# Channel mixing read from the PSUM bank of the transposition, without GpSimd

### What does this kernel compute?

```python
x_prev = jnp.concatenate([jnp.zeros((B, 1, C)), x[:, :-1, :]], axis=1)
xr = mu_r * x + (1.0 - mu_r) * x_prev
xk = mu_k * x + (1.0 - mu_k) * x_prev
r = sigmoid(einsum('btc,dc->btd', xr, W_r))
k = einsum('btc,dc->btd', xk, W_k)
out = r * einsum('btc,dc->btd', square(relu(k)), W_v)
```

### Which lines change?

ScalarE still copies the transposed tokens to xT, but no longer marks the bank as emptied. VectorE waits for that copy, subtracts xT's shifted columns from the bank in place, and makes the four halves of XK and XR from the difference in the bank and xT in SBUF. The last mix marks the bank as emptied, and ffn_r waits for that mark. GpSimd has no step xT0. VectorE's chain semaphore has one more link in each half of the loop.

```diff
-            def xT0(p):
-                b, v = p.result("xT0")
-                pool.wait_ge(emptied[b], v)
-                pl.tensor_tensor(two(p.u, DIFF), xT[p.u][:, :, 1:T + 1], xT[p.u][:, :, 0:T], ALU.subtract)\
-                  .then_inc(at("diff_ready", p.g)[0], 1)
...
+            def turned(p):
+                b, v = p.result("xT0")
+                act.wait_ge(full[b], v)
+                ac.activation(xT[p.u][:, :, 1:T + 1], bank2(b), ACT.Copy).then_inc(at("x_turned", p.g)[0], 1)
...
-                      "probsT": copied("probsT", PT), "xT0": transposed("xT0"), "ffn_kr": ffn_kr,
+                      "probsT": copied("probsT", PT), "xT0": turned, "ffn_kr": ffn_kr,
...
             def xT0(p):
 
                 u = p.u
-                dve.wait_ge(*at("diff_ready", p.g))
-                for name, dst, done in (("mu_k", XK, "xk_ready"), ("mu_r", XR, "xr_ready")):
+                b, v = p.result("xT0")
+                dve.wait_ge(*at("x_turned", p.g))
+                chain_.link(p, vc.tensor_tensor(bank2(b), bank2(b), xT[u][:, :, 0:T], ALU.subtract))
+                for name, dst, done in (("mu_k", XK, at("xk_ready", p.g)[0]), ("mu_r", XR, emptied[b])):
                     for ft in range(FT):
-                        last = vc.scalar_tensor_tensor(out=two(u, dst)[:, ft, :], in0=two(u, DIFF)[:, ft, :],
+                        last = vc.scalar_tensor_tensor(out=two(u, dst)[:, ft, :], in0=bank2(b)[:, ft, :],
                                                        scalar=vcol(name, ft), in1=xT[u][:, ft, 0:T],
                                                        op0=ALU.mult, op1=ALU.add)
-                    last.then_inc(at(done, p.g)[0], 1)
+                    last.then_inc(done, 1)
...
             def ffn_kr(p):
                 pe.wait_ge(*at("xk_ready", p.g))
                 feature_major(free_bank(p, "ffn_kr", 0), "ffn_k", two(p.u, XK))
-                pe.wait_ge(*at("xr_ready", p.g))
+                wait_emptied(p, "xT0")
                 token_major(free_bank(p, "ffn_kr", 1), "ffn_r", tok(p.u, XR))
```

More of the change, by code:

```diff
@@ L304, in mk_vit_tower @@
         HTs, QK, VT, EX, PT, AT_ = 13, 15, 17, 18, 19, 20
-        DIFF, XR, XK, RELU, KSQ, TANH, GATED, MID = 21, 22, 23, 24, 25, 26, 27, 28
+        XR, XK, RELU, KSQ, TANH, GATED, MID = 22, 23, 24, 25, 26, 27, 28
         DX, XM, TMP, XF, XXX, ZT = 5, 6, (7, 4), 8, 13, 14
@@ L377, in mk_vit_tower @@
         for name, n in [("base_ready", 1), ("h_ready", 1), ("max_ready", 1),
-                        ("diff_ready", 1), ("xr_ready", 1), ("xk_ready", 1), ("ksq_ready", 1),
+                        ("x_turned", 1), ("xk_ready", 1), ("ksq_ready", 1),
                         ("xm_ready", 1), ("mixed", NMIX),
@@ L747, in mix_out @@
                 rstd_of(p, 4)
-            run(pool, {"norm0": norm0, "norm1": norm1, "base": base, "attn_out": attn_out, "xT0": xT0, "ffn_v": ffn_v,
+            run(pool, {"norm0": norm0, "norm1": norm1, "base": base, "attn_out": attn_out, "ffn_v": ffn_v,
                        "mixA": mix("mixA"), "mixB": mix("mixB"), "decay": decay, "values": values, "factors": factors,
@@ L1167, in _ @@
             dve.wait_ge(small_in, 16 * 10)
-            chain_ = Chain(dve, main_dve_chain, 2 * 30)
+            chain_ = Chain(dve, main_dve_chain, 2 * 31)
             def moments(p, n, x):
```

### What did one profiled run look like?

The page is one execution under the profiler, slowest core; times in us unless marked ns, Lnnn a source line. Parts: engine busy times, 40 slices in busy tenths (PEclk is TensorE's granted clock), DMA queues, the critical chain, the costliest instruction groups (busy, mean ns, idle before and its releaser), DMA issues.

```text
span 651.0 us, 12001 instructions
## 1 busy us (share of the span) xinstructions
PE 550.6 (85%) x4345; PEld 431.7 (66%) x4345; DVE 456.6 (70%) x969; ACT 272.2 (42%) x594; POOL 235.6 (36%) x327
## 2 busy tenths in 40 slices
PE   2627876498679999999999999999989999975897
PEld 2427863266556867677777767776878677854776
DVE  6899802237878885979497959785977697586642
ACT  5835362322553534354335424542554254223420
POOL 2088701324543343424334432542354324035000
PEclk9958996889889999999999999999999999987999
DMA  8802320101010001000100010000000000000000
GB/s 254 239 1 48 71 51 0 16 2 17 0 18 2 1 2 34 0 3 0 35 1 0 1 32 1 0 0 17 1 1 2 18 1 1 3 16 1 1 18 16
DMA packets 29908, 14.97 MB, mean 23 GB/s; under 512 B 18536, under 2 KB 28448, under 8 KB 29856
## 3 DMA queue, kind: packets, MB, share of 16 engines
q1 hardware_dynamic: 29856, 14.30, 8.6%
HBM read 10.11 MB, written 4.19 MB: 22 GB/s over the span
## 4 chain that ended last, share of the span: by engine, by line
PE 38%; DVE 33%; issue 14%; ACT 8%; POOL 4%; DMA 1%; DVEq 0%; SPq 0%; POOLq 0%; ACTq 0%
PE bank L1533 10%; PE bank L1525 10%; PE bank L1695 5%; DVE arena L1233 4%; PE bank L1517 3%; DVE arena L1276 2%; PE bank L1552 2%; DVE arena L1303 2%; ACT arena L867 2%; ACT arena L972 2%; PE bank L1605 2%; DVE arena L1295 2%; DVE arena L1104 2%; DVE bank L1103 2%; PE bank L1728 2%
## 5 line engine op out<-in xcount | busy, mean ns | idle before, releaser
L1525 PE MATMUL bank<-arena,weightsT 128*128 128x256 f32 x640 | 155.2, 394 | 5.8 <-DVE arena L1233 5.0
L1533 PE MATMUL bank<-weightsT,arena 128*128 128x256 f32 x576 | 137.3, 389 | 15.5 <-DVE arena L1337 7.9
L1525 PEld LDWEIGHTS bank<-arena,weightsT 128*128 128x128 f32 x640 | 121.3, 195 | 32.2 <-issue 7.7
L1533 PEld LDWEIGHTS bank<-weightsT,arena 128*128 128x128 f32 x576 | 109.6, 194 | 37.0 <-DVE arena L1233 10.1
L706 POOL TENSOR_TENSOR arena<-arena,xT 128x512 f32<-128x512 f32 x40 | 46.6, 1190 | 93.1 <-DVE arena L1276 93.1
L669 POOL TENSOR_SCALAR shift<-meanvar 128x2 f32<-128x2 f32 x40 | 7.7, 191 | 174.1 <-DVE meanvar L1177 159.7
L1337 DVE COPY_PREDICATED arena<-above,bank 128x256 f32<-128x256 int32 x128 | 46.2, 437 | 14.1 <-ACT arena L972 13.7
L1517 PE MATMUL bank<-ident,arena 128*128 128x128 f32 x224 | 36.2, 290 | 22.5 <-ACT arena L867 16.4
L1233 DVE SCALAR_TENSOR_TENSOR arena<-arena,vec,xT 128x256 f32<-128x256 f32 x32 | 42.1, 1372 | 16.0 <-POOL arena L694 16.0
L1491 PE MATMUL bank<-arena 128*64 128x32 f32 x1024 | 34.2, 232 | 22.3 <-POOL arena L643 18.7
L972 ACT ACTIVATE arena<-bank 128x256 f32<-128x256 f32 x128 | 38.7, 389 | 33.4 <-PE bank L1695 33.4
(11 more groups left out here) (186 smaller groups left out, 917.2 us busy)
## 6 DMA issues: line engine op xcount, KB each, us to landing
generated_tokens<-out_sb SPq DMA_DIRECT2D x16, 128.0 KB, 2.4
tokens_in<-generated_tokens SPq DMA_DIRECT2D x16, 128.0 KB, 2.9
out<-out_sb SPq DMA_DIRECT2D x8, 256.0 KB, 2.2
arena<-in_x SPq DMA_DIRECT2D x2, 512.0 KB, 4.8
arena<-in_L_attn_qkv_w SPq DMA_DIRECT2D x1, 768.0 KB, 7.7
arena<-in_L_ffn_w_gate SPq DMA_DIRECT2D x1, 768.0 KB, 8.8
arena<-in_L_ffn_w_up SPq DMA_DIRECT2D x1, 768.0 KB, 10.4
arena<-in_L_ffn_w_down SPq DMA_DIRECT2D x1, 768.0 KB, 9.8
```

The lines of the kernel that those rows point to most:

```text
L1525: last = mm(bank2(b)[:, ft, :], w(name, kt, c0 + ft * P, P), x[:, kt, :], start=(kt == 0), stop=(kt == FT - 1))
L1533: last = mm(bank2(b)[:, tt, :], x(kt, tt), w(name, kt, 0, D), start=(kt == 0), stop=(kt == kts - 1))
```

### How long did it take before?

| | |
|---|---|
| time, median of 3 | 653.03 us (649.44 to 656.75) |
| the profiled execution, its own time | 652.75 us |
| its span in the profile | 651.0 us |
| TensorE matmul busy | 550.6 us, 85% |
| VectorE busy | 456.6 us, 70% |
| ScalarE busy | 272.2 us, 42% |
| GpSimd busy | 235.6 us, 36% |
| granted TensorE clock, mean | 0.953 of full |
| chain that ended last | PE 38%, DVE 33%, issue 14%, ACT 8%, POOL 4% |

### Did it help?

New time over old: 0.9831, so faster.

The kernel with the change takes 641.03 us (median of 4 runs, 639.27 to 641.64), the kernel before 652.54 us in the runs beside it (649.44 to 656.75). The ratio is 0.9831, with a 95% interval of 0.9805 to 0.9858: about 11.5 us less, faster.

The account below looks back on a forecast made before the run. TensorE, busy 85% of the span, was taken to bound the loop, so only its waits could be won: 7.9 and 2.5 us make 10.4, with 0.4 allowed for new waits; 653 - 10 = 643 us, range 636 to 650.

Parts of the forecast that it names:

- the sign in another operation: VectorE's mixes average 1372 ns, the same operation with one PSUM source 477 ns; read as VectorE and GpSimd colliding in SBUF.
- The mixes are shorter with a PSUM source: VectorE's four mixes per steady batch: 0.48 us each instead of 5.78 us together, ending near 295.0, 4 us earlier.
- The rival at 661 us: Mixes stay at 5.8 us despite PSUM, ffn_k waits 2.5 us for its bank, adding some 8 us; slower given 0.06.
- The bank of xT0 is held longer, and harmlessly: The bank ffn_k takes comes free at 295.0 rather than 292.3, still 1.3 us in time.
- GpSimd's products move forward, and hurt nothing: In the steady batch, GpSimd's products can move to 288, beside copies that read PSUM, taken to be unhurt.
- The wait ahead of ffn_r goes: TensorE's wait behind L1337, 1.34 us in the batch shown, vanishes: 7.9 us in 6 times.
- Half of TensorE's 5.0 us behind the mixes goes: Of TensorE's 5.0 us of waits behind L1233, in 2 places, about half goes: 2.5 us.
- What I allowed for new waits (0.4 us): Allowance of 0.4 us for new waits, set against the 10.4 us of gains.

### Why was the prediction right, and what it mis-sized?

The prediction was 643 us with a range of 636 to 650, and 641.03 us were measured.

**The main cause.** VectorE's four mixes read two SBUF tiles each while GpSimd ran three products from SBUF, and they held each other up: 5.78 us for work that takes 1.66. This made TensorE idle in the seven batches in which the two met: 2.28 us in batch 1 and 7.9 us in the six after it. (In batch 0 nothing ran beside the mixes, and they took 1.67 us.) With one source in PSUM the mixes took 478 ns each instead of 1372, and the five steady batches 303.15 us instead of 312.37. That it is this collision was shown from both sides. With the products forced beside the mixes, the kernel took 641.24 us when the mixes read the difference from PSUM and 649.65 us when they read it from SBUF (303.18 and 310.01 us for the five steady batches). These 8.4 us are most of the gain; the kernel at 649.65 us differs from the kernel before only in that VectorE takes the difference and the hand-over through GpSimd is gone, and its five steady batches are 2.4 us shorter for it. With SBUF sources and merely GpSimd's products moved ahead of its difference, the five steady batches took 303.18 us too, though the whole kernel took 649.81 us, because in batch 1 the products were ready too late and the difference had to wait for them.

The prediction saw the sign in another operation, which took 477 ns with a source in PSUM; the same operation on two SBUF tiles took 482 ns elsewhere in the kernel before, which already pointed at GpSimd and not at the memory of the source. The Trainium skill, on the page "SBUF — State Buffer", section "Who interferes with whom", states that a VectorE instruction with two SBUF inputs contends with a GpSimd instruction that reads SBUF, while one with at most one SBUF input, outside the 2-port modes, does not. The trace agrees on both counts (1.47 and 2.57 us for single mixes beside products, and 1.66 us for all four with a PSUM source beside the first two of the same products). The Trainium skill also states on that page, in the section "Summary: rules for kernel authors", that of two such instructions the second one to issue blocks until the first finishes. The trace agrees: in the kernel before, the third mix of the batch at 293 us started 0.25 us after a product, and was over only after that product had ended at 298.49.

**The mixes are shorter with a PSUM source.** Predicted were 0.48 us each and an end some 2.7 us after the copy; measured were 0.478 and 2.4. The rival at 661 us, in which the mixes stay slow in spite of PSUM, did not happen even when the first two products were made to run beside them.

**The bank of xT0 is held longer, and harmlessly.** ffn_k writes this bank, which VectorE now frees after the last mix. It did so at 287.94 in the batch at 286 us, and TensorE reached ffn_k at about 289.5 (16 matmuls of gate_up1 come first, from 285.88, and took 3.65 us before). The 1.3 us of slack forecast were about 1.6.

**GpSimd's products move forward, and hurt nothing.** They ran from 281.2, 4.3 us ahead of the difference, as predicted, beside copies that read PSUM. Those four copies took 1.44 us, as before.

**The wait ahead of ffn_r goes: right, but the term was too small.** I took only TensorE's visible 1.34 us per batch, 7.9 us in six. A steady batch gained 9.22 / 5 = 1.84 us. The rest was the 0.40 us that the weight load of ffn_k waited for XK, and some 0.1 us in ffn_r's own matmuls, 1.97 us before and 1.89 after. The prediction read 296.3 us as the time at which TensorE had finished gate_up1; it is where the weight load of ffn_k started, after those 0.40 us.

**Half of TensorE's 5.0 us behind the mixes goes: right as a wait, too small as time.** The 2.28 us of batch 1 went, and of the 2.72 us of batch 0 2.33 stayed. But the stretch from batch 1 to 2 gained 4.0 us. Here are TensorE's rows just after that wait, before and after the change:

```profile
173.97 3.62 PE L1525 MATMUL bank<-arena,weightsT 128*128 128x256 f32 x8 [2.28 <-DVE arena L1233]
```

```profile
170.69 1.99 PE L1526 MATMUL bank<-arena,weightsT 128*128 128x256 f32 x8
```

Before, the 8 matmuls behind the wait took 3.62 us and the granted clock of the 5 us from 171.0 was 0.79; after, the same matmuls took 1.99 us, at 1.00 in the 5 us from 169.7. From 174 to 177 us the clock was 0.50, the lower level of 1.2 GHz; it had been 1.00 until the wait was all but over. The wait thus cost its own 2.28 us and 1.6 us more of matmuls at the lower level.

**What I allowed for new waits (0.4 us) was the wrong kind of loss.** No new wait appeared. What came back was 4.9 us at the end. Busy time of the engines, granted clock and DMA of the last stretch, before and after:

```profile
core 0: us, PE busy (x) PEld busy (x) DVE busy (x) ACT busy (x) POOL busy (x), PEclk, DMA share, GB/s
568.19:651.00 82.81, 64.94 (x409) 51.51 (x407) 47.15 (x105) 21.74 (x49) 15.72 (x19) 0.94 0.03 10
```

```profile
core 0: us, PE busy (x) PEld busy (x) DVE busy (x) ACT busy (x) POOL busy (x), PEclk, DMA share, GB/s
552.22:639.90 87.68, 70.64 (x409) 55.51 (x407) 47.15 (x105) 21.65 (x49) 15.75 (x19) 0.86 0.03 10
```

TensorE's waits in the two are the same to 0.1 us (4.9 and 4.8 us for the longest), but for one of 0.7 us that is gone, and its busy time is 5.7 us longer at a granted clock of 0.86 instead of 0.94. Read in steps of 1 us, the clock was at its lower level for about 10 us of this stretch before and about 24 us after. The loss is not an accident of one trace: in the four other kernels that I ran the stretch took 84.9 to 87.8 us, all longer than the 82.8 of before, and the kernel with the change in which GpSimd waits for the transposed tokens ahead of its products took 87.8 us, again with 24 us at the lower level. Over whole runs the granted clock was 0.939 to 0.952 in the four of the kernel after, and 0.943 to 0.955 in ten of the kernel before, so the two overlap. That the change has a part in it is thus likely but not shown, and by what step it would lower the clock there is open.

So the total was near by luck, because two terms that were too small met a loss that I had not foreseen: batches 2 to 7 gained 10.7 us (9.2 + 1.5) where I had 7.9, the time up to the mixes of batch 2 fell by 5.3 us (1.3 + 4.0) where I had 2.5, and the end lost 4.9 where I had allowed 0.4. The gain of batch 1 is also what the PSUM bank adds to simply freeing GpSimd: with the difference on VectorE but in SBUF, the kernel took 644.33 us, as the mixes of that batch still ran into the products and took 4.64 us; from batch 1 to 2 it needed 6.1 us more than the kernel after, and got 2.8 us back in the last stretch.

### What carries over to other kernels?

When an element-wise operation on VectorE takes on average three times what single ones of it take (1372 ns against 0.47 us here), look at what GpSimd runs beside it before moving work: if both read SBUF, either the order of GpSimd's list or a source that stays in PSUM takes the stretch away. Look also for the same operation elsewhere in the kernel: here it took 482 ns on two SBUF tiles, so the memory was not slow by itself. The order helps only where GpSimd's work is ready early enough (649.81 us, as it was not in batch 1); the PSUM source helped in batch 1 too, and made the kernel indifferent to whether the products run before the mixes or beside them (641.03 and 641.24 us). In sizing the gain, read the wait of the weight load as well as that of the matmul, and look at how fast the matmuls behind the wait ran.

### What did the runs show of the hardware that I had not expected?

- A mix with the scalar from SBUF, one source in SBUF and one in PSUM lost nothing to GpSimd products that read two SBUF tiles each (1.66 us for four mixes beside two products), and the products lost nothing either (1.27 us each).
- With two SBUF sources the two engines took turns instruction by instruction: in the batch at 293 us the first three mixes stretched to between 1.4 and 2.6 us, each over some 0.3 us after the end of a product, and GpSimd's products of 1.27 to 1.29 us stretched to as much as 1.78 us.
- TensorE's wait for XK in batch 1 was 1.79, 2.28, 3.79 and 4.79 us in four of the kernels, and each time the eight matmuls behind it ran at nearly half pace (3.68, 3.62, 3.78 and 3.78 us, against 1.99 us in the two kernels with no such wait). Up to the start of the block matmuls behind ffn_r, the wait cost 1.6 to 2.7 us beyond its own length. The length of an idle time alone did not decide it: in the kernel before TensorE was also idle for 2.3 us from 165.7 us on, and the clock stayed at 1.00 behind that; it fell only after the second such gap. The waits of 1.34 us in the loop, where the granted clock was 1.00, had no such price.
